# Attention in a transformer layer: the order of the batches' stages on all engines

## The chip, the cores and the metric

One core of one Trainium2 chip. The metric is the time of one execution on the device in microseconds (us), as the median of repeated runs. TensorE (PE) does matmuls and transposes, VectorE (DVE), ScalarE (ACT) and GpSimd (POOL) do the rest, and SyncE (SP) issues the transfers.

## The reference

Eight sequences of 256 tokens with 128 features go through one attention layer and one feed-forward layer with experts.

```
q,k,v = x@Wq+bq, x@Wk, x@Wv                 # 16 heads of 8 features
scores = q.k/sqrt(8) - slope[h]*position[k], causal
out    = softmax(scores) @ v ; x = layernorm(x + out@Wo + bo)
# then twice over: a router picks 2 of 6 experts, 2 shared experts,
# gated units silu(..)*.., down projection, rms norm; at the end a layernorm
```

## The kernel before, in words

Each engine has a queue of instructions whose order is written out by hand, and semaphores join the queues. After a start (loads, projections to q, k and v, maxima of batch 0), the attention runs over the eight sequences, called batches b = 0 to 7, from 35 to 152 us of the profiled execution. Then the feed-forward part runs in eight steps of 512 tokens to the end.

The softmax needs the row maxima ahead of the exponentials. So PE computes the scores twice: in one layout for the maxima, a batch ahead, and in another, with the negated maximum added as rows of the contraction, for the exponential. Short names for the stages that PE issues, for a batch b:

- **M0 to M11** of b+1, `scores_for_max` (L1244, L1246): a bank of 512 columns each; M0, M3, M6, M9 fill it with the causal mask over 512 columns, the others over 256. There are two banks. M(k) waits until DVE has reduced the bank of M(k-2) (L854, call it m(k-2)).
- **X** of b+1, `transpose_m` (L1288): needs all twelve maxima and their split into two parts on DVE (`split_m`, L861 and L863). ACT copies the result (`copy_m`, L685) and SP transfers it into the stack of q (L364), for the next batch's exponentials.
- **E0 to E3** of b, `scores_for_exp` (L1255, L1259): two halves, 1024 and 512 columns. ACT takes the exponential (`exps`, L669), two instructions, and POOL sets the forbidden half to zero (`causal_select`, L540 and L542). The halves of the banks are free for the next E when ACT has read them.
- **A0 to A3**, `product_with_v` (L1273, L1277): in four column tiles of 32. ACT copies each result (`copy_av`, L676).
- **T0, T1**, `transpose_o` (L1299), with `normalise` on DVE behind each (L869, L873); **N**, `transpose_norm` (L1305), copied by ACT (`copy_onT`, L732); **R**, `project` (L1311), the output projection; then `residual`, `moments`, `layernorm` on DVE with `rstd` on POOL between.

In steady state PE runs in batch b, from X(b) on (what isn't marked is of batch b for A and E, of b+1 for M, of b-1 for T, N and R):

A2(b-1) M0 A3(b-1) M1 M2 T0 E0 M3 M4 E1 M5 T1 A0 M6 M7 E2 N M8 M9 A1 M10 R M11 E3 X

DVE runs m0 to m11 with `layernorm(b-2)` behind m1, `normalise` behind m3 and m6, then `split_m(b+1)`, `residual(b-1)`, `moments(b-1)`. The last batch has no M and takes in the router's first work (`transposes`, `gates`, `route`, `weigh`, `weights_t`), and the feed-forward part's first matmuls surround what is left of batch 7.

Of the kernel before, what the change touches and what calls it, by code (L numbers as in the profile page):

```python
# [32 lines left out]
P = 128  # L33
B, S, D = 8, 256, 128
# [7 lines left out]
HU = H // U  # L42
# [7 lines left out]
WARM_FIRST, WARM_SPLITS, WARM_STACK, WARM_ROWS, WARM_LAST = 7, 3, 6, 10, 3  # L50
# [12 lines left out]
def program(nc, x, Wq, bq, Wk, Wv, Wo, bo, router_W, router_b, gate_bias, exp_Wup, exp_bup, exp_Wg, exp_bg,  # L63
# [3 lines left out]
    with ctx:  # L67
# [441 lines left out]
        def _(pool):  # L509
# [46 lines left out]

            def batch(b, p, first, last):
                if last:

                    pool.wait_ge(st_done, 8 * (B - 1))  # L560
                    pool.memset(w_tok_s[:].bitcast(F32), 0.0).then_inc(wtok_zero, 1)
                    for q in range(2):
                        pool.memset(w_t[q][:].bitcast(F32), 0.0).then_inc(wt_ready, 1)
                        pool.wait_ge(wt_ready, 2 * q + 1)
                        pool.memset(w_t[q][0:BIAS_ROWS, :].bitcast(F32), float(NS)).then_inc(wt_ready, 1)
                for u in range(U):
                    for half in range(2):
                        causal_select(4 * b + u, u % 2, half)
                    if b == 1:
                        x_with_bias(u)  # L570
                    if u == 1 and not last:
                        stage_v(b + 1, 1 - p)
                if not first:
                    rstd(b - 1)

# [3 lines left out]
            pool.wait_ge(v_copied, NG)  # L579
            batch(0, 0, True, False)  # L580
            for b in range(1, B - 1):
                batch(b, b % 2, False, False)
            batch(B - 1, 1, False, True)


# [43 lines left out]
        def _(act):  # L629
# [33 lines left out]

            def exps(n, r):
                for half, bank, lo, w in ((0, exp_bank0, 0, HU * S), (1, exp_bank1, HU * S, HU * P)):
                    act.wait_ge(st_done, 2 * n + half + 1)
                    if not half:
                        wait_from_1(act, av_done, n - 1)
                    act.activation(probs[r][:, lo:lo + w], bank, ACT.Exp).then_inc(exp_done, 1)  # L669
# [34 lines left out]
            def batch(b, p, first, last):  # L704

                if not first:
                    copy_av(b - 1, 1 - p, 3)
                if last:
                    high_part(0)
                exps(4 * b, 0)  # L710
                exps(4 * b + 1, 1)
                copy_av(b, p, 0)
                exps(4 * b + 2, 0)
                if last:
                    high_part(1)
                if not first:
                    copy_onT(b - 1)
                copy_av(b, p, 1)
                if last:
                    router_tanh(0)  # L720
                exps(4 * b + 3, 1)
                if last:
                    act.wait_ge(wt_ready, 4)
                    weights_t(0)
                if not last:
                    copy_m(b + 1)
                copy_av(b, p, 2)

# [42 lines left out]


            copy_av(B - 1, 1, 3)
            silu_of(0, 0)
# [24 lines left out]
        def _(dve):  # L799
# [168 lines left out]

            def batch(b, behind, last):


                for k in range(NBANK):
                    if not last:
                        maxima(b + 1, k)
                    if k == 1 and behind > 1:
                        if b == 2:

                            dve.wait_ge(rows_out[3], 16 * 3)
                        layernorm(b - 2)
                    if k == 2 and last:  # L980
                        low_part(0)
                    if k in (3, 6) and behind:
                        normalise(b - 1, k // 4)
                    if k == 5 and last:
                        route(0, 0, (0,))
                    if k == 10 and last:
                        route(0, 0, (1, 2))
                        low_part(1)
                        weigh(0)
                if not last:  # L990
                    split_m(b + 1)
                if behind:
                    residual(b - 1)
                    moments(b - 1)

# [17 lines left out]

            batch(0, 0, False)

            batch(1, 1, False)
            for b in range(2, B // 2):
                batch(b, 2, False)
            dve.wait_ge(fw_in, 16 * FW_REST)
# [7 lines left out]
            for b in range(B // 2, B - 1):  # L1027
                batch(b, 2, False)
            batch(B - 1, 2, True)

# [13 lines left out]

            route(1, 0, range(3))
            normalise(B - 1, 0)
            unit(0, 0)
# [123 lines left out]
        def _(pe):  # L1171
# [194 lines left out]

            def batch(b, p, first, last):


                def maxima(*ks):  # L1370
                    if not last:
                        for k in ks:
                            scores_for_max(b + 1, k)

                maxima(0)
                if last:
                    transposes(0)
                if not first:
                    product_with_v(b - 1, 1 - p, 3)
                maxima(1, 2)  # L1380
                if not first:
                    transpose_o(b - 1, 1 - p, 0)
                scores_for_exp(b, 0)
                if last:
                    keep_warm(WARM_LAST, ident_bf[:], 1)
                maxima(3, 4)
                scores_for_exp(b, 1)
                maxima(5)
                if last:
                    pe.wait_ge(rw_split, 5)  # L1390
                    gates(0)
                if not first:
                    transpose_o(b - 1, 1 - p, 1)
                product_with_v(b, p, 0)
                maxima(6, 7)
                scores_for_exp(b, 2)
                if last:
                    transposes(1)
                if not first:
                    transpose_norm(b - 1)  # L1400
                maxima(8, 9)
                product_with_v(b, p, 1)
                maxima(10)
                if not first:
                    project(b - 1)
                maxima(11)
                scores_for_exp(b, 3)
                if last:
                    weights_t(0)
                    gates(1)  # L1410
                if not last:
                    transpose_m(b + 1)
                product_with_v(b, p, 2)
# [42 lines left out]
            pe.wait_ge(o_loaded, 32)  # L1456
            for b in range(B):
                batch(b, b % 2, b == 0, b == B - 1)

# [8 lines left out]

            product_with_v(B - 1, 1, 3)

            pe.wait_ge(exp_done, 8 * B)
            gate(0, 0)
            transpose_o(B - 1, 1, 0)
            up(0, 0)
# [96 lines left out]
```

## Time and profile before

| | |
|---|---|
| median of 3 runs | 326.18 us (326.11 to 328.38) |
| the profiled execution | 325.63 us, of which 323.6 from the first to the last instruction |
| PE matmuls busy | 299.5 us, 93% of the span |
| DVE, ACT, POOL busy | 230.0, 146.9, 168.2 us |
| granted TensorE clock | 0.99 mean |

Busy PE includes the latency of matmuls that overlap, so it isn't a measure of the rate. The distance from one stage's first start to the next stage's start is used instead: it holds both the stage's cost and any wait of the next.

A row of a timeline has the start in us from the first instruction, the duration in us (of all merged instructions, when the count behind x is over 1), the engine, the line, the operation, output<-inputs with partitions x elements, the count, and in brackets the engine's idle time before it with what ended it. PEld is PE's loading of weights. A row of busy times by stretch has the stretch, its length, the busy us of PE, PEld, DVE, ACT and POOL with their instructions, the granted clock, the share of the DMA engines and GB/s.

### The profile page before, as it was taken

How to read it: one execution, taken by the hardware profiler on the slowest of the kernel's cores; microseconds unless marked ns; L12 is line 12 of the kernel's file. 1: busy time of each engine (PE TensorE's matmuls, PEld its weight loads, DVE VectorE, ACT ScalarE, POOL GpSimd, SP SyncE). 2: the span in 40 equal slices, each digit the busy share in tenths (PEclk: the TensorE clock that was granted, in tenths of full speed). 3: DMA queues.
4: the chain of work that ended last, by engine and by line, in shares of the span. 5: the costliest groups of instructions: out<-in, count | busy, mean ns of one | idle time of the engine just before them, and what ended most of it. 6: DMA issues, size and time to landing. Idle time of an engine off the chain costs nothing.

```text
span 323.6 us, 6326 instructions
## 1 busy us (share of the span) xinstructions
PE 299.5 (93%) x2224; PEld 237.9 (74%) x2240; DVE 230.0 (71%) x534; ACT 146.9 (45%) x297; POOL 168.2 (52%) x251
## 2 busy tenths in 40 slices
PE   7999899999989999999989999999999999999860
PEld 3867557576667666677788888888888888888650
DVE  4567766878787877859676496684966759677775
ACT  3633364544646555568433433635335352254200
POOL 4950165854536445474362574716546274583754
PEclk9999999999999999999999999999999999999995
DMA  6767594041323110000514050240603205042111
GB/s 187 232 204 235 172 354 141 3 131 32 105 28 93 55 48 7 2 5 5 194 47 151 2 192 4 59 140 4 195 2 110 87 4 195 2 148 81 34 32 32
DMA packets 27540, 30.38 MB, mean 94 GB/s; under 512 B 3026, under 2 KB 18998, under 8 KB 27510
## 3 DMA queue, kind: packets, MB, share of 16 engines
q1 hardware_dynamic: 27012, 29.75, 29.1%
q8 instruction: 18, 0.29, 0.4%
q10 hardware_dynamic: 498, 0.23, 0.3%
q14 instruction: 12, 0.10, 0.1%
HBM read 22.27 MB, written 7.50 MB: 92 GB/s over the span
## 4 chain that ended last, share of the span: by engine, by line
PE 67%; DVE 11%; issue 9%; POOL 8%; ACT 2%; DMA 1%; POOLq 0%; ACTq 0%; DVEq 0%
PE banks L1316 19%; PE banks L1363 11%; PE banks L1246 7%; POOL silu_w L610 5%; PE banks L1273 4%; PE banks L1244 4%; PE banks L1255 4%; DVE m_neg L854 3%; PE banks L1259 2%; PE banks L1299 2%; PE banks L1217 2%; PE banks L1277 2%; PE banks L1203 1%; DMA w_in<-in_L_attn_Wq_dram 1%; PE banks L1186 1%
## 5 line engine op out<-in xcount | busy, mean ns | idle before, releaser
L1316 PE MATMUL banks<-f_hi,up_gate 128*128 128x512 f32 x256 | 97.1, 417 | 2.5 <-DVE hid_w L1043 2.0
L854 DVE TENSOR_REDUCE m_neg<-banks 128x2 f32<-128x512 f32 (+1 forms) x96 | 64.5, 687 | 25.6 <-PE banks L1246 24.5
L610 POOL TENSOR_TENSOR silu_w<-silu,wb_sb 128x512 f32<-128x512 f32 x48 | 62.3, 1311 | 20.7 <-ACT silu L763 15.7
L763 ACT ACTIVATE silu<-banks,gate_b 128x512 f32<-128x512 f32 x64 | 43.6, 684 | 46.3 <-PE banks L1316 29.7
L669 ACT ACTIVATE probs<-banks 128x1024 f32<-128x1024 f32 x64 | 48.4, 808 | 34.2 <-PE banks L1255 34.2
L1043 DVE SCALAR_TENSOR_TENSOR hid_w<-banks,b_cols,silu_w 128x512 f32<-128x512 f32 x48 | 35.8, 746 | 36.2 <-POOL silu_w L610 34.0
L1316 PEld LDWEIGHTS banks<-f_hi,up_gate 128*128 128x128 f32 x256 | 48.2, 188 | 13.0 <-DVE hid_w L1043 4.2
L1363 PEld LDWEIGHTS banks<-down_w,hid_w 128*128 128x128 f32 x384 | 50.1, 191 | 5.7 <-DVE hid_w L1043 1.7
L1363 PE MATMUL banks<-down_w,hid_w 128*128 128x128 f32 x384 | 50.8, 275 | 1.3 <-DVE hid_w L1043 1.3
L1316 PE MATMUL banks<-f_lo,up_gate 128*128 128x512 f32 x128 | 50.0, 391 | 0.0
L540 POOL TENSOR_TENSOR step<-step 1x1 f32<-1x1 f32 x64 | 11.7, 183 | 67.6 <-ACT probs L669 67.6
L1246 PE MATMUL banks<-k_st,q_st 104*128 104x512 f32 x96 | 45.8, 514 | 0.0
L542 POOL TENSOR_SCALAR_AFFINE_SELECT probs<-probs 128x512 f32<-128x512 f32 x64 | 40.0, 625 | 0.0
L600 POOL TENSOR_TENSOR hid_sum<-hid_s 128x512 f32<-128x512 f32 x8 | 10.4, 1296 | 49.9 <-DVE hid_s L1043 49.9
L1244 PE MATMUL banks<-causal_bf,ident_bf 128*128 128x256 bf16 (+1 forms) x83 | 25.5, 307 | 1.7 <-DVE m_neg L854 1.7
L1316 PEld LDWEIGHTS banks<-f_lo,up_gate 128*128 128x128 f32 x128 | 24.4, 190 | 2.5
L1255 PE MATMUL banks<-q_st,k_st 112*128 112x256 f32 x128 | 21.9, 294 | 0.1
L1244 PEld LDWEIGHTS banks<-causal_bf,ident_bf 128*128 128x128 bf16 x96 | 9.3, 97 | 16.5 <-issue 9.4
L1255 PEld LDWEIGHTS banks<-q_st,k_st 112*128 112x128 f32 x128 | 18.4, 190 | 3.6 <-issue 2.7
L1273 PE MATMUL banks<-probs,v_st 128*32 128x256 f32 x256 | 20.4, 391 | 0.0
L676 ACT COPY o_t<-banks 128x256 f32<-128x256 f32 x32 | 12.0, 374 | 18.2 <-PE banks L1277 18.1
L1246 PEld LDWEIGHTS banks<-k_st,q_st 104*128 104x128 f32 x96 | 19.2, 200 | 0.1
(175 smaller groups left out, 477.4 us busy)
## 6 DMA issues: line engine op xcount, KB each, us to landing
wb_sb<-w_rows SPq DMA_DIRECT2D x48, 256.0 KB, 4.5
q_st<-qk_rows SPq DMA_DIRECT2D x8, 384.0 KB
k_st<-qk_rows SPq DMA_DIRECT2D x32, 96.0 KB
x_sb<-in_L_attn_x_dram SPq DMA_DIRECT2D x4, 256.0 KB, 4.2
qk_rows<-qk_parts SPq DMA_DIRECT2D x2, 512.0 KB, 3.2
qk_rows<-qk_parts SPq DMA_DIRECT2D x1, 1024.0 KB, 4.6
qk_rows<-xb_sb SPq DMA_DIRECT2D x1, 1024.0 KB, 4.8
qk_rows<-x SPq DMA_DIRECT2D x1, 1024.0 KB, 5.2
```

What stands on the lines that cost most here:

```text
L542: pool.affine_select(out=v, in_=v, compare_op=ALU.is_ge, fill=0.0, base=0, pattern=[[0, HU], [1, P]], channel_multiplier=-1).then_inc(sel_ ...
L610: pool.tensor_tensor(silu_w[e % 2][:], silu[e % 2][:], wb_sb[s % 2][:, e, :], ALU.mult).then_inc(silu_w_done, 1)
L669: act.activation(probs[r][:, lo:lo + w], bank, ACT.Exp).then_inc(exp_done, 1)
L763: act.activation(silu[u % 2][:], gate_bank[u % 2], ACT.Silu, bias=gate_b[:, weights_of(u):weights_of(u) + 1]).then_inc(silu_done, 1)
L854: dve.tensor_reduce(dst, max_bank[k % 2].rearrange("p (h k) -> p h k", h=heads), AX.X, ALU.max, negate=True).then_inc(max_done, 1)
L1043: dve.scalar_tensor_tensor(out=dst[:], in0=up_bank[u % 2], scalar=up_b, in1=factor[:], op0=ALU.add, op1=ALU.mult).then_inc(hid_done, 1)
L1244: pe.matmul(bank.rearrange("p (h k) -> p h k", h=heads)[:, :, width - P:width], ident_bf[:], causal_bf[:, 0:heads, :], start=True, stop=Fa ...
L1246: pe.matmul(bank.rearrange("p (h k) -> p h k", h=heads), q_st[p][0:ROWS_MAX, u, q0:q0 + P], k_st[p][0:ROWS_MAX, first:first + heads, 0:width],
L1255: last = pe.matmul(exp_bank0[:, S * j:S * j + S], k_st[p][0:ROWS_EXP, HU * u + j, 0:P], q_st[p][0:ROWS_EXP, u, :])
L1273: pe.matmul(av_bank[r][32 * j:32 * j + 32, :], v_st[p][:, 0, U * j + u, :], probs[r][:, S * j:S * j + S], start=True, stop=False, skip_gro ...
L1316: last = pe.matmul(bank, w, f[s % NF][:], start=(k == 0), stop=(k == 2))
L1363: last = pe.matmul(bank[:, P * t:P * t + P], tile[:, P * t:P * t + P], w, start=(first and opens), stop=last_one, skip_group_check=True)
```

## The change

The attention's order, in the names from above. PE, steady state, from X(b) on, is now

M0 M1 R(b-2) M2 M3 A2(b-1) A3(b-1) E0 M4 M5 T0 E1 M6 M7 T1 M8 M9 A0 A1 E2 N M10 M11 E3 X

DVE: m0 m1 `residual(b-2)` m2 m3 `moments(b-2)` m4 m5 `normalise` m6 m7 `normalise` m8 m9 `layernorm(b-2)` m10 m11 `split_m`. ACT: the exponential of E3 has `copy_m` between its two halves, and `copy_av` 0 and 1 stand behind the exponentials of E1, 2 and 3 at the start of the next batch. POOL: `rstd(b-2)` behind the selects of E0. No work is added or taken away; the projection of batch b-1 happens in batch b+1, and that of batch 5 so falls into the last batch. The last batch has an order of its own, with `gates(1)` ahead of E3, `weights_t(0)` behind it, and the first feed-forward gate ahead of A3(7).

```diff
@@ -566,21 +566,20 @@
                 for u in range(U):
                     for half in range(2):
                         causal_select(4 * b + u, u % 2, half)
+                    if u == 0 and b >= 2:
+                        rstd(b - 2)
                     if b == 1:
                         x_with_bias(u)
                     if u == 1 and not last:
                         stage_v(b + 1, 1 - p)
-                if not first:
-                    rstd(b - 1)
             pool.wait_ge(v_copied, 1)
             stage_v(0, 0)
             pool.wait_ge(o_loaded, 32)
             pool.wait_ge(v_copied, NG)
-            batch(0, 0, True, False)
-            for b in range(1, B - 1):
-                batch(b, b % 2, False, False)
-            batch(B - 1, 1, False, True)
+            for b in range(B):
+                batch(b, b % 2, b == B - 1)
+            rstd(B - 2)
             def rms(s):
@@ -661,8 +660,9 @@
                 copy_v(g, 3 * g + 2)
                 x_high(g + 2)
-            def exps(n, r):
-                for half, bank, lo, w in ((0, exp_bank0, 0, HU * S), (1, exp_bank1, HU * S, HU * P)):
+            def exps(n, r, halves=(0, 1)):
+                for half in halves:
+                    bank, lo, w = ((exp_bank0, 0, HU * S), (exp_bank1, HU * S, HU * P))[half]
                     act.wait_ge(st_done, 2 * n + half + 1)
                     if not half:
                         wait_from_1(act, av_done, n - 1)
@@ -703,28 +703,32 @@
             def batch(b, p, first, last):
-                if not first:
-                    copy_av(b - 1, 1 - p, 3)
                 if last:
                     high_part(0)
+                if not first:
+                    copy_av(b - 1, 1 - p, 2)
+                    copy_av(b - 1, 1 - p, 3)
                 exps(4 * b, 0)
                 exps(4 * b + 1, 1)
+                if last:
+                    high_part(1)
                 copy_av(b, p, 0)
+                if not last:
+                    copy_av(b, p, 1)
                 exps(4 * b + 2, 0)
                 if last:
-                    high_part(1)
+                    copy_av(b, p, 1)
                 if not first:
                     copy_onT(b - 1)
-                copy_av(b, p, 1)
                 if last:
                     router_tanh(0)
-                exps(4 * b + 3, 1)
-                if last:
+                    exps(4 * b + 3, 1)
                     act.wait_ge(wt_ready, 4)
                     weights_t(0)
-                if not last:
+                else:
+                    exps(4 * b + 3, 1, (0,))
                     copy_m(b + 1)
-                copy_av(b, p, 2)
+                    exps(4 * b + 3, 1, (1,))
             def copy_onT(b):
                 wait_from_1(act, onT_done, b + 1)
@@ -770,6 +774,7 @@
                 last.then_inc(ms_done, 1)
+            copy_av(B - 1, 1, 2)
             copy_av(B - 1, 1, 3)
             silu_of(0, 0)
             for s, (g, rnd) in enumerate(steps):
@@ -966,32 +971,36 @@
                 dve.wait_ge(router_done, ROUTER_STEPS * s + ROUTER_STEPS - 1)
                 dve.tensor_tensor(w_tok_s[:, :, E:2 * E], raw, w_tok_s[:, :, 0:E].bitcast(F32), ALU.subtract).then_inc(router_done, 1)
-            def batch(b, behind, last):
+            def batch(b, behind):
                 for k in range(NBANK):
-                    if not last:
-                        maxima(b + 1, k)
+                    maxima(b + 1, k)
                     if k == 1 and behind > 1:
+                        residual(b - 2)
+                    if k == 3 and behind > 1:
+                        moments(b - 2)
+                    if k in (5, 7) and behind:
+                        normalise(b - 1, (k - 5) // 2)
+                    if k == 9 and behind > 1:
                         if b == 2:
                             dve.wait_ge(rows_out[3], 16 * 3)
                         layernorm(b - 2)
-                    if k == 2 and last:
-                        low_part(0)
-                    if k in (3, 6) and behind:
-                        normalise(b - 1, k // 4)
-                    if k == 5 and last:
-                        route(0, 0, (0,))
-                    if k == 10 and last:
-                        route(0, 0, (1, 2))
-                        low_part(1)
-                        weigh(0)
-                if not last:
-                    split_m(b + 1)
-                if behind:
-                    residual(b - 1)
-                    moments(b - 1)
+                split_m(b + 1)
+            def last_batch(b):
+                residual(b - 2)
+                low_part(0)
+                moments(b - 2)
+                normalise(b - 1, 0)
+                route(0, 0, (0,))
+                normalise(b - 1, 1)
+                route(0, 0, (1, 2))
+                low_part(1)
+                layernorm(b - 2)
+                weigh(0)
             dve.wait_ge(fw_first, 16 * FW_FIRST)
@@ -1043,6 +1051,8 @@
                 dve.scalar_tensor_tensor(out=dst[:], in0=up_bank[u % 2], scalar=up_b, in1=factor[:], op0=ALU.add, op1=ALU.mult).then_inc(hid_done, 1)
             route(1, 0, range(3))
+            residual(B - 2)
+            moments(B - 2)
             normalise(B - 1, 0)
             unit(0, 0)
             normalise(B - 1, 1)
@@ -1364,52 +1374,60 @@
                 return last
-            def batch(b, p, first, last):
+            def batch(b, p, first):
                 def maxima(*ks):
-                    if not last:
-                        for k in ks:
-                            scores_for_max(b + 1, k)
-                maxima(0)
-                if last:
-                    transposes(0)
+                    for k in ks:
+                        scores_for_max(b + 1, k)
+                maxima(0, 1)
+                if b >= 2:
+                    project(b - 2)
+                maxima(2, 3)
                 if not first:
+                    product_with_v(b - 1, 1 - p, 2)
                     product_with_v(b - 1, 1 - p, 3)
-                maxima(1, 2)
+                scores_for_exp(b, 0)
+                maxima(4, 5)
                 if not first:
                     transpose_o(b - 1, 1 - p, 0)
-                scores_for_exp(b, 0)
-                if last:
-                    keep_warm(WARM_LAST, ident_bf[:], 1)
-                maxima(3, 4)
                 scores_for_exp(b, 1)
-                maxima(5)
-                if last:
-                    pe.wait_ge(rw_split, 5)
-                    gates(0)
+                maxima(6, 7)
                 if not first:
                     transpose_o(b - 1, 1 - p, 1)
+                maxima(8, 9)
                 product_with_v(b, p, 0)
-                maxima(6, 7)
+                product_with_v(b, p, 1)
                 scores_for_exp(b, 2)
-                if last:
-                    transposes(1)
                 if not first:
                     transpose_norm(b - 1)
-                maxima(8, 9)
+                maxima(10, 11)
+                scores_for_exp(b, 3)
+                transpose_m(b + 1)
+            def last_batch(b, p):
+                transposes(0)
+                project(b - 2)
+                product_with_v(b - 1, 1 - p, 2)
+                product_with_v(b - 1, 1 - p, 3)
+                scores_for_exp(b, 0)
+                keep_warm(WARM_LAST, ident_bf[:], 1)
+                transpose_o(b - 1, 1 - p, 0)
+                pe.wait_ge(rw_split, 5)
+                gates(0)
+                scores_for_exp(b, 1)
+                transpose_o(b - 1, 1 - p, 1)
+                transposes(1)
+                product_with_v(b, p, 0)
+                scores_for_exp(b, 2)
                 product_with_v(b, p, 1)
-                maxima(10)
-                if not first:
-                    project(b - 1)
-                maxima(11)
+                transpose_norm(b - 1)
+                gates(1)
                 scores_for_exp(b, 3)
-                if last:
-                    weights_t(0)
-                    gates(1)
-                if not last:
-                    transpose_m(b + 1)
+                weights_t(0)
+                project(b - 1)
                 product_with_v(b, p, 2)
@@ -1466,10 +1485,9 @@
                 wait_from_1(pe, hid_done, N * s + NS + e + 1)
                 down(s, s % 2, hid_w[e % 3], down_w[:, e, :], False, e == E - 1).then_inc(down_done, 1)
-            product_with_v(B - 1, 1, 3)
             pe.wait_ge(exp_done, 8 * B)
             gate(0, 0)
+            product_with_v(B - 1, 1, 3)
             transpose_o(B - 1, 1, 0)
             up(0, 0)
             transpose_o(B - 1, 1, 1)
```

## Rows read from the trace of the kernel before

**Rows 1.** Timeline of PE: X of batches 1, 5 and 7.
```profile
46.99 0.39 PE L1288 MATMUL banks<-ident,m_split 128*32 128x128 f32 x2 [0.59 <-DVE m_split L863]
...
106.71 0.39 PE L1288 MATMUL banks<-ident,m_split 128*32 128x128 f32 x2 [0.35 <-DVE m_split L863]
...
135.66 0.39 PE L1288 MATMUL banks<-ident,m_split 128*32 128x128 f32 x2 [0.36 <-DVE m_split L863]
135.99 0.64 PE L1273 MATMUL banks<-probs,v_st 128*32 128x256 f32 x8
```

**Rows 2.** Timeline of PE, batch 5: T0, E0 and the start of M3.
```profile
109.88 0.60 PE L1299 MATMUL banks<-ident,o_t 128*128 128x128 f32 x4
110.23 0.72 PE L1255 MATMUL banks<-q_st,k_st 112*128 112x256 f32 x4
110.79 0.56 PE L1259 MATMUL banks<-q_st,k_st 112*128 112x128 f32 x4
111.19 0.39 PE L1244 MATMUL banks<-causal_bf,ident_bf 128*128 128x512 bf16 x1
```

**Rows 3.** Timeline of PE, batch 5: from E2's second half to X.
```profile
116.08 0.56 PE L1259 MATMUL banks<-q_st,k_st 112*128 112x128 f32 x4
116.68 0.44 PE L1305 MATMUL banks<-ident,o_norm 128*128 128x128 f32 x2
116.95 0.27 PE L1244 MATMUL banks<-causal_bf,ident_bf 128*128 128x256 bf16 x1
...
117.31 0.39 PE L1244 MATMUL banks<-causal_bf,ident_bf 128*128 128x512 bf16 x1
...
117.86 0.64 PE L1273 MATMUL banks<-probs,v_st 128*32 128x256 f32 x8
...
118.65 0.28 PE L1244 MATMUL banks<-causal_bf,ident_bf 128*128 128x256 bf16 x1
...
119.02 0.61 PE L1311 MATMUL banks<-wo,o_norm_t 128*128 128x128 f32 x4
119.46 0.27 PE L1244 MATMUL banks<-causal_bf,ident_bf 128*128 128x256 bf16 x1
...
120.28 0.56 PE L1259 MATMUL banks<-q_st,k_st 112*128 112x128 f32 x4
121.19 0.39 PE L1288 MATMUL banks<-ident,m_split 128*32 128x128 f32 x2 [0.35 <-DVE m_split L863]
```

**Rows 4.** Timeline of PE, batch 0: M0 and M2.
```profile
35.30 0.39 PE L1244 MATMUL banks<-causal_bf,ident_bf 128*128 128x512 bf16 x1
...
36.70 0.28 PE L1244 MATMUL banks<-causal_bf,ident_bf 128*128 128x256 bf16 x1 [0.42 <-DVE m_neg L854]
```

**Rows 5.** Timeline of DVE: reduces in batches 0 and 4, and one m11.
```profile
35.95 2.00 DVE L854 TENSOR_REDUCE m_neg<-banks 128x4 f32<-128x512 f32 x3 [0.71 <-PE banks L1246]
...
94.29 1.28 DVE L854 TENSOR_REDUCE m_neg<-banks 128x4 f32<-128x512 f32 x2
...
105.52 0.69 DVE L854 TENSOR_REDUCE m_neg<-banks 128x2 f32<-128x512 f32 x1
```

**Rows 6.** Timeline of PE, last batch: A2(7) and A3(7), one behind the other.
```profile
150.57 0.64 PE L1273 MATMUL banks<-probs,v_st 128*32 128x256 f32 x8
...
151.25 0.61 PE L1273 MATMUL banks<-probs,v_st 128*32 128x256 f32 x8
```

**Rows 7.** Timelines of ACT and POOL: exponentials of E0, and a select that belongs to them.
```profile
110.99 1.51 ACT L669 ACTIVATE probs<-banks 128x1024 f32<-128x1024 f32 x2 [1.33 <-PE banks L1255]
...
112.23 0.63 POOL L542 TENSOR_SCALAR_AFFINE_SELECT probs<-probs 128x512 f32<-128x512 f32 x1
```

**Rows 8.** Busy time of the engines in one stretch, the last batch.
```profile
135.70:152.00 16.30, 14.84 (x174) 11.18 (x175) 11.93 (x41) 11.31 (x22) 11.08 (x27) 1.00 0.02 5
```

**Rows 9.** Timeline of DVE, last batch: the first routing's start, and low_part.
```profile
143.03 0.18 DVE L925 TENSOR_TENSOR g_part<-banks,rout_b 128x24 f32<-128x24 f32 x1 [2.67 <-PE banks L1349]
...
148.00 0.68 DVE L904 TENSOR_TENSOR f_lo<-banks,f_hi 128x512 fp32r<-128x512 f32 x1
```

More of the change, by code:

```diff
@@ L555, in x_with_bias, with batch @@
                                    bo_all[:].rearrange("p (o d) -> p o d", o=1).broadcast_to((P, GT, D)), ALU.add).then_inc(xb_ready, 1)
-            def batch(b, p, first, last):
+            def batch(b, p, last):
                 if last:
@@ L1012, in _ @@
             qk_low(3)
-            batch(0, 0, False)
-            batch(1, 1, False)
+            batch(0, 0)
+            batch(1, 1)
             for b in range(2, B // 2):
-                batch(b, 2, False)
+                batch(b, 2)
             dve.wait_ge(fw_in, 16 * FW_REST)
@@ L1027, in _ @@
             for b in range(B // 2, B - 1):
-                batch(b, 2, False)
-            batch(B - 1, 2, True)
+                batch(b, 2)
+            last_batch(B - 1)
             def unit(s, u):
@@ L1364, in down @@
                 return last
-            def batch(b, p, first, last):
+            def batch(b, p, first):
                 def maxima(*ks):
-                    if not last:
-                        for k in ks:
-                            scores_for_max(b + 1, k)
-                maxima(0)
-                if last:
-                    transposes(0)
+                    for k in ks:
[4 more added lines that the diff above has]
+                maxima(2, 3)
@@ L1456, in _ @@
             pe.wait_ge(o_loaded, 32)
-            for b in range(B):
-                batch(b, b % 2, b == 0, b == B - 1)
+            for b in range(B - 1):
+                batch(b, b % 2, b == 0)
+            last_batch(B - 1, 1)
             def up(s, u):
```

## The prediction

> **What bounds the kernel now.** I read the table of busy times first, then PE's timeline of the attention, then those of DVE, ACT and POOL beside it. The reader is to see that PE has something to do nearly all the time, with DVE at 230.0 of 323.6 us the next, so that a reordering can only win what PE waits, or what its stages cost in one order and not in another. So the timeline of PE decides, read as steps from start to start. From X(1) at 46.99 to X(7) at 135.66 six batches take 88.67 us [rows 1]. Batch 5 takes 121.19 - 106.71 = 14.48 [rows 1, 3]; the mean of the six is 14.78, because two of them lose more on PE's wait for DVE at their start, and I compare with the sum.
>
> **Prices of the stages**, as steps: T 0.35, E behind a T 0.96 (0.56 + 0.40) [rows 2]. N 0.27, an M with the mask over 256 columns 0.36, an M over 512 columns ahead of a product 0.55, a product ahead of an M 0.79, R 0.44 [rows 3]. X 0.33 [rows 1]. Two products in a row: the first costs 0.68 [rows 6], so a pair saves 0.11, twice a batch.
>
> **The waits of now.** E2's second half lasts 116.68 - 116.08 = 0.60 where E0's lasts 0.40 [rows 2, 3]: N waits 0.20 for `normalise`. E3's second half lasts 121.19 - 120.28 = 0.91 [rows 3]: X waits 0.51, for the chain M11, m11, split. That chain is 121.19 - 119.46 = 1.73 from M11 on, and from the start of an m11 it is 106.71 - 105.52 = 1.19 [rows 1, 3, 5]; so 0.54, say 0.55, lies between an M's start and its reduce.
>
> **Where DVE sets the pace.** M2 starts 36.70 - 35.30 = 1.40 behind M0 [rows 4], since its bank must be reduced. Two reduces in a row take 1.28, one takes 0.69, so the next follows 0.60 behind [rows 5]. Hence M3 can't start sooner than 1.40 + 0.60 = 2.00 behind M0, and from M10 to X, when both stand together, it is 0.55 + 0.60 + 1.19 = 2.34. These two distances are what the new order has to be measured by.
>
> **The new steady batch**, stretch by stretch:
> - X to M0: 0.33.
> - M0 M1 R M2 to M3: PE's own steps are about 0.47 + 0.36 + 0.44 + 0.36 = 1.63 (0.47 for M0 is an estimate, 0.55 less the 0.08 that I put on the entry into a product). Bound by the reduces: 2.00, with `residual` behind m1 hidden, as m2 then still has until M4.
> - M3 A2 A3 E0 M4 M5 T0 E1 to M6: 0.55 + 0.68 + 0.79 + 0.96 + 0.36 + 0.36 + 0.35 + 0.96 = 5.01. No reduce is late here: m0 to m3, `residual` and `moments` are over before M4 has run. `moments` no longer stands ahead of m0. E1 follows E0 by 2.03; ACT starts 0.76 behind E0 and needs 1.51 for both halves [rows 2, 7], so the first bank is free at some 1.8 and the second before its half of E1. No wait.
> - M6 M7 T1 M8 to M9: own steps 1.54, bound by the reduces 2.00 again.
> - M9 A0 A1 E2 N to M10: 0.55 + 0.68 + 0.79 + 0.96 + 0.27 = 3.25. `normalise` is done by then, so N's 0.20 goes. `layernorm` lies in the time of the two products.
> - M10 M11 E3 to X: PE's own steps are 0.36 for M10, 120.28 - 119.46 = 0.82 for M11 and E3's first half, and 0.40 for its second [rows 2, 3], together 1.58; bound 2.34. The wait of X grows from 0.51 to 0.76, since nothing stands between M10 and M11 any more. That is the edit which speaks most against the change.
>
> Sum 0.33 + 2.00 + 5.01 + 2.00 + 3.25 + 2.34 = 14.93, of which waits 0.37 + 0.46 + 0.76 = 1.59. Six batches 89.58, against 88.67: **+0.9**. The two slow starts of now are in that difference: DVE's extra work there comes to lie ahead of m0, beside X and M0, and costs nothing in the new order.
>
> **What is hidden.** The chain from X over ACT's `copy_m` and SP's transfers to E0 has 110.23 - 106.71 = 3.52 today, with no wait [rows 1, 2]; it gets 0.33 + 2.00 + 0.55 + 0.68 + 0.79 = 4.35, and `copy_m` isn't later, for it now stands ahead of the second half of the exponential. That half ends some 0.6 later, and its select (0.63, [rows 7]) with it, some 2.2 behind X; A3 reaches it at 3.6. For A1: E1's exponentials end 0.76 + 1.51 = 2.27 behind E1, the selects by about 3.5, and A1's second half comes at 0.96 + 2.00 + 0.55 + 0.68 + 0.45 = 4.6. If these covers were gone, each late select would cost its whole delay, for PE has nothing else ahead. R one batch later costs nothing of itself, as its reader `layernorm` has slack until the router wants the tokens.
>
> **Batch 0** has no T, N, R: 2.00 + (0.55 + 0.96 + 0.36 + 0.36 + 0.96 and about 0.15 for the bank of E1, 3.34) + 2.00 + (0.55 + 0.68 + 0.79 + 0.96 = 2.98) + 2.34 = 12.66, against 46.99 - 35.30 = 11.69 [rows 1, 4]: **+1.0**.
>
> **The last batch** gets R(5), 0.44. Its stretch now has 16.30 - 14.84 = 1.46 of idle PE [rows 8]. Bounds: +0.4 if no wait goes, and -1.0 if all do. Order by order some go (E3 and `weights_t` stand further from what they need, and a feed-forward gate covers the selects ahead of A3(7)) and others come (`gates(1)` ahead of E3 waits for `low_part(1)`, which stands behind the first routing on DVE). I take **-0.3**, the middle.
>
> Sum: 0.9 + 1.0 - 0.3 = +1.6 on the profiled execution's 325.63, which gives 327.2. The median of the runs is 0.55 above it, so the forecast is **327.7**. Unknown costs: 0.04 either way on each of the 21 stretches bound by reduces (0.8), up to 0.1 more on each of the 13 E's behind a product, a place for which I took the price behind a T (1.3), and the ends of the last batch (0.7 either way). That is 326.2 to 330.5.
>
> **A rule.** Entering and leaving products in column tiles costs in the rows 0.11 for a leave and an entry together [rows 3, 6]. The Trainium skill, TensorEngine Tiling (Array Packing), Key Properties, says that a change of tiling mode drains TensorE. By that rule the eight changes of a batch become four, and each of the two pairs gives back more than its own 0.11.
>
> **The rivals.**
> - **Each change of the tile shape costs a full drain.** If each of the four changes that go were worth 0.11, and not each pair of them, the batch would be 0.22 shorter, seven times 1.5 us: 326.2. It is for this that an M ahead of a product takes 0.55 and one ahead of an M about 0.47. Against: what the gaps save inside a stretch bound by the reduces is lost in it. The page named above is the source of this rival's mechanism.
> - **The reduces don't hold PE back.** If the three waits per batch didn't form, the batch would take 14.93 - 1.59 = 13.34, and the time would be 327.7 - 7 x 1.59 = 316.6; with half of them 322.1. For: DVE is freed of `residual` and `moments` at the start, and the scores stand sooner. Against: M2 waited on m0 though nothing else was before it [rows 4, 5], and 1.40, 2.00 and 2.34 are sums of an M and reduces only, which the new order doesn't shorten.
> - **Slower: the first routing holds the last batch.** `gates(1)` now stands ahead of E3, the last exponentials and so the first gate, which needs them all. It waits for `low_part(1)`, which came 148.00 + 0.68 - 143.03 = 5.65 behind the routing's first operation [rows 9]. In the new order PE has E1, T1, four transposes of tokens, A0, E2, A1 and N in that time, 0.96 + 0.35 + 0.35 + 0.79 + 0.96 + 0.79 + 0.27 = 4.47, so a wait of 1.2 opens if the routing is as slow as today. With 0.8 more, which the wait hands on to `weights_t(0)` and the first routing's results, it is 327.7 + 2.0 = 329.7. It decides from a delay of 1.7 on.
>
> **How the numbers follow.** The forecast's case 0.55; the drains 0.15; waits that don't form 0.12, of which most reach under 322.9; the slower case 0.18. A measurement of this kernel tells about 1% (3.3 us) from no change: that is 322.9 and 329.4. So faster 0.11, within 0.68, slower 0.21. The range 323.8 to 330.8 takes in the first two cases and most of the last.
>
> **What would show it.** Right: steady X to X of 14.8 to 15.0 with PE idle ahead of X some 0.7 for `m_split`, and idle or long steps ahead of M3 and M9 for `m_neg`; no wait ahead of N; in pairs, 0.68 from product to product. Wrong: X to X under 14.5, M3 nearer than 1.9 behind M0, a wait ahead of a product for a select or ahead of E0 for a transfer, or a granted clock under 1.00 in the attention.

## The result, and the profile after

The changed kernel takes 332.24 us (median of 4, 330.88 to 333.70) against 327.05 us of the kernel before beside it: ratio 1.0153, 95% interval 1.0118 to 1.0187. On another chip the same kernel took 330.94 against 326.32, ratio 1.0138 (1.0110 to 1.0166). It is slower by 1.4 to 1.5%, 4.6 to 5.2 us, where 327.7 (+1.6) was forecast and 330.8 was the range's end. The start ahead of the attention also varies by 1 us from one execution to another: X(0) came at 32.78 in the profiled run of before, at 33.84 and 32.73 in two of after. So what follows is read from X to X.

PE's timeline of batch 1 after the change, with the other X's. Lines 1254 and 1256 are the scores for maxima, 1269 is E's second half, 1298 is X:

```profile
49.35 0.39 PE L1298 MATMUL banks<-ident,m_split 128*32 128x128 f32 x2 [0.67 <-DVE m_split L868]
49.59 0.38 PE L1254 MATMUL banks<-causal_bf,ident_bf 128*128 128x512 bf16 x1
...
51.59 0.39 PE L1254 MATMUL banks<-causal_bf,ident_bf 128*128 128x512 bf16 x1
...
56.58 0.39 PE L1254 MATMUL banks<-causal_bf,ident_bf 128*128 128x512 bf16 x1
...
58.59 0.39 PE L1254 MATMUL banks<-causal_bf,ident_bf 128*128 128x512 bf16 x1
...
61.80 0.27 PE L1254 MATMUL banks<-causal_bf,ident_bf 128*128 128x256 bf16 x1
...
63.08 0.56 PE L1269 MATMUL banks<-q_st,k_st 112*128 112x128 f32 x4
66.27 0.61 PE L1298 MATMUL banks<-ident,m_split 128*32 128x128 f32 x2 [2.62 <-DVE m_split L868]
...
83.63 0.40 PE L1298 MATMUL banks<-ident,m_split 128*32 128x128 f32 x2 [0.66 <-DVE m_split L868]
98.58 0.40 PE L1298 MATMUL banks<-ident,m_split 128*32 128x128 f32 x2 [0.67 <-DVE m_split L868]
...
143.60 0.40 PE L1298 MATMUL banks<-ident,m_split 128*32 128x128 f32 x2 [0.66 <-DVE m_split L868]
```

Against [rows 1]: the six batches from X(1) to X(7) take 94.25 us, where they took 88.67. Batch 3 takes 98.58 - 83.63 = 14.95, and the later ones 14.96 to 15.09; the steady batch of before took 14.48. Batch 1 takes 16.92 and batch 2 17.36. Inside batch 1 the stretches are those of the forecast: X to M0 0.24, M0 to M3 2.00, M3 to M6 4.99, M6 to M9 2.01, M9 to M10 3.21. Only the last one isn't: M10 to X is 4.47, and PE stands idle for 2.62 us.

What DVE and GpSimd do there. DVE first, then GpSimd (POOL), both of the kernel after:

```profile
62.34 1.29 DVE L859 TENSOR_REDUCE m_neg<-banks 128x2 f32<-128x512 f32 x2 [2.12 <-PE banks L1256]
63.66 2.32 DVE L866 CAST m_split<-m_neg 128x32 fp32r<-128x32 f32 x1
66.02 0.19 DVE L868 TENSOR_TENSOR m_split<-m_neg,m_split 128x32 fp32r<-128x32 f32 x1
```

```profile
62.61 0.63 POOL L542 TENSOR_SCALAR_AFFINE_SELECT probs<-probs 128x512 f32<-128x512 f32 x1
63.21 0.19 POOL L540 TENSOR_TENSOR step<-step 1x1 f32<-1x1 f32 x1
63.35 0.63 POOL L542 TENSOR_SCALAR_AFFINE_SELECT probs<-probs 128x512 f32<-128x512 f32 x1
63.96 1.25 POOL L554 TENSOR_TENSOR xb_sb<-x_sb,bo_all 128x512 f32<-128x512 f32 x1
65.18 0.18 POOL L540 TENSOR_TENSOR step<-step 1x1 f32<-1x1 f32 x1
65.32 0.63 POOL L542 TENSOR_SCALAR_AFFINE_SELECT probs<-probs 128x512 f32<-128x512 f32 x1
```

The copy of 32 numbers per partition, the first half of `split_m`, lasts 2.32 us. It starts in the middle of GpSimd's work and ends at 65.98, when GpSimd's string of select, addition (`x_with_bias`) and select ends, at 65.95. The Trainium skill, SBUF — State Buffer, Who interferes with whom, says that copies and casts on VectorE can take a pair of SBUF ports that they share with GpSimd, and that the one that comes second is fully blocked. This case agrees that the copy stood still: it ends 0.03 us behind GpSimd's string. But it was held past the end of three big operations on GpSimd, the rest of a select, the addition and a select, not of one. The rows show that the copy was held and for how long; that it was the ports that held it is the reason of the Trainium skill, which no run here tests by itself.

The stretches X(1) to X(2), X(2) to X(3), X(3) to X(4) of after, as busy times by stretch (columns as in rows 8):

```profile
49.35:66.27 16.92, 13.70 (x133) 9.44 (x133) 11.16 (x18) 8.17 (x15) 10.84 (x22) 0.98 0.25 77
66.27:83.63 17.36, 16.62 (x136) 11.47 (x137) 11.01 (x26) 8.17 (x14) 7.57 (x17) 0.83 0.27 76
83.63:98.58 14.95, 14.12 (x137) 10.00 (x137) 10.73 (x28) 8.18 (x15) 7.06 (x18) 1.00 0.30 67
```

Behind the idle time the mean granted clock is 0.83 in batch 2, and 1.00 again in batch 3. So for part of batch 2 PE runs at the lower of its two levels, 1.2 instead of 2.4 GHz; a score of 512 columns there takes 0.99 instead of 0.58 to 0.59:

```profile
66.74 0.99 PE L1256 MATMUL banks<-k_st,q_st 104*128 104x512 f32 x1
...
68.19 1.06 PE L1321 MATMUL banks<-wo,o_norm_t 128*128 128x128 f32 x4
```

The same kind of meeting was in the trace of before, at another place. There the variance of `moments` ran into a select and GpSimd's addition, with 1.98 us where it takes 0.73 in most batches and 0.17 undisturbed, and M2 waited 0.85 us. Rows of the kernel before, of DVE, of POOL and of PE:

```profile
62.76 1.98 DVE L894 TENSOR_SCALAR var<-mv 128x2 f32<-128x2 f32 x1
```

```profile
62.85 0.62 POOL L542 TENSOR_SCALAR_AFFINE_SELECT probs<-probs 128x512 f32<-128x512 f32 x1
63.45 1.26 POOL L554 TENSOR_TENSOR xb_sb<-x_sb,bo_all 128x512 f32<-128x512 f32 x1
```

```profile
65.39 0.28 PE L1244 MATMUL banks<-causal_bf,ident_bf 128*128 128x256 bf16 x1 [0.85 <-DVE m_neg L854]
```

### The profile page after: what moved, and what is told of

Its sections match the earlier page's. It is cut to its first block, busy times and chain, and to the rows that moved or that the text cites. A ratio compares the mean times of both kernels' runs of the same rounds, so it can differ in the third digit from the quotient of the medians.

```text
span 331.2 us, 6342 instructions
## 1 busy us (share of the span) xinstructions
PE 302.8 (91%) x2240; PEld 240.6 (73%) x2240; DVE 227.0 (69%) x534; ACT 148.0 (45%) x297; POOL 168.7 (51%) x251
## 4 chain that ended last, share of the span: by engine, by line
PE 63%; DVE 11%; issue 9%; POOL 8%; SPq 5%; ACT 1%; DMA 1%; POOLq 0%; DVEq 0%
PE banks L1326 19%; PE banks L1373 11%; DVE m_neg L859 7%; POOL silu_w L609 5%; PE banks L1283 5%; PE banks L1256 5%; PE banks L1265 5%; PE banks L1254 4%; PE banks L1269 3%; PE banks L1287 2%; DVE m_split L866 2%; PE banks L1309 1%; PE banks L1359 1%; PE banks L1366 1%; PE banks L1341 1%
## 5 line engine op out<-in xcount | busy, mean ns | idle before, releaser
L859 DVE TENSOR_REDUCE m_neg<-banks 128x2 f32<-128x512 f32 (+1 forms) x96 | 62.4, 686 | 35.1 <-PE banks L1256 34.8
L669 ACT ACTIVATE probs<-banks 128x1024 f32<-128x1024 f32 x64 | 49.1, 807 | 15.9 <-PE banks L1265 15.0
L1256 PE MATMUL banks<-k_st,q_st 104*128 104x512 f32 x96 | 47.0, 529 | 0.0
L1254 PE MATMUL banks<-causal_bf,ident_bf 128*128 128x256 bf16 (+1 forms) x96 | 31.3, 326 | 3.2 <-DVE m_neg L859 1.3
L1265 PE MATMUL banks<-q_st,k_st 112*128 112x256 f32 x128 | 23.2, 304 | 0.2
L1265 PEld LDWEIGHTS banks<-q_st,k_st 112*128 112x128 f32 x128 | 17.2, 189 | 4.7 <-issue 4.5
```

What stands on the lines that cost most here:

```text
L859: dve.tensor_reduce(dst, max_bank[k % 2].rearrange("p (h k) -> p h k", h=heads), AX.X, ALU.max, negate=True).then_inc(max_done, 1)
L1254: pe.matmul(bank.rearrange("p (h k) -> p h k", h=heads)[:, :, width - P:width], ident_bf[:], causal_bf[:, 0:heads, :], start=True, stop=Fa ...
L1256: pe.matmul(bank.rearrange("p (h k) -> p h k", h=heads), q_st[p][0:ROWS_MAX, u, q0:q0 + P], k_st[p][0:ROWS_MAX, first:first + heads, 0:width],
L1265: last = pe.matmul(exp_bank0[:, S * j:S * j + S], k_st[p][0:ROWS_EXP, HU * u + j, 0:P], q_st[p][0:ROWS_EXP, u, :])
```

## The experiments

Each was timed beside the kernel before, on the same chip; rows with the same time of the kernel before are of one chip, so only these can be compared in us with each other. Times are medians.

| kernel | us | before beside it | ratio (95%) | steady X to X |
|---|---|---|---|---|
| the changed kernel | 332.24 | 327.05 | 1.0153 (1.0118 to 1.0187) | 14.95 |
| after_again | 330.94 | 326.32 | 1.0138 (1.0110 to 1.0166) | 14.95 |
| after_warm | 330.02 | 326.37 | 1.0115 (1.0095 to 1.0134) | 14.95 |
| after_xb | 328.17 | 326.37 | 1.0063 (1.0042 to 1.0084) | 14.94 |
| after_tail | 326.22 | 326.06 | 1.0004 (0.9995 to 1.0013) | 14.72 |
| after_gaps | 322.08 | 326.06 | 0.9869 (0.9848 to 0.9890) | 14.15 |
| after_best | 322.07 | 326.06 | 0.9867 (0.9853 to 0.9882) | 14.15 |
| before_pair | 325.77 | 326.37 | 0.9985 (0.9975 to 0.9995) | 14.34 |
| before_xb | 325.34 | 326.37 | 0.9959 (0.9944 to 0.9975) | 14.48 |
| before_pair_xb | 324.20 | 326.06 | 0.9936 (0.9921 to 0.9951) | 14.33 |

**after_xb: GpSimd's additions spread.** In GpSimd's `batch`, of the changed kernel:

```diff
-                    if b == 1:
-                        x_with_bias(u)
+                    if u == 1 and 1 <= b <= NG:
+                        x_with_bias(b - 1)
```

Expected: 

> The new order as it is, but GpSimd adds the output bias to x once in each of batches 1 to 4 (behind the selects of the second group of heads), not four times in batch 1. Nothing is left out. Theory A (GpSimd's string of additions at the end of batch 1 blocks the copy in split_m, 2.32 us instead of 0.36 to 0.59, PE idles 2.62 us and the clock falls behind it): from X(1) to X(2) about 14.9 instead of 16.92, from X(2) to X(3) about 14.95 instead of 17.36, clock 1.00 in both, the time 4 us under the new kernel's, some 327.5 to 328.5. Rival B (the loss in batches 1 and 2 is of the order itself, or of transfers that share these batches): X to X stays at 16.9 and 17.4, time 331 to 333.

Measured: X(1) to X(2) 14.94, X(2) to X(3) 14.93, 328.17 us. DVE's copy ahead of X(2), and the two X's, first DVE and then PE:

```profile
62.95 0.35 DVE L866 CAST m_split<-m_neg 128x32 fp32r<-128x32 f32 x1
```

```profile
63.58 0.39 PE L1298 MATMUL banks<-ident,m_split 128*32 128x128 f32 x2 [0.66 <-DVE m_split L868]
78.51 0.39 PE L1298 MATMUL banks<-ident,m_split 128*32 128x128 f32 x2 [0.66 <-DVE m_split L868]
```

Both losses are gone with the one edit, on an engine that never was the bound. 1.8 us over the kernel before are left. That is not yet the price of the order itself, for the kernel before has a meeting of its own, which before_xb below takes away: with the additions spread in both, the new order takes 328.17 and the old one 325.34 on the same chip, so the order itself costs 2.8 us.

**after_warm: the idle time filled.** In PE's `batch`, of the changed kernel, with GpSimd as it was:

```diff
                 scores_for_exp(b, 3)
+                if b == 1:
+                    for _ in range(22):
+                        pe.matmul(banks[:, 5, S:2 * S], ident_bf[:], causal_bf[:, 0:2, :].rearrange("p n k -> p (n k)"))
                 transpose_m(b + 1)
```

Expected: 

> The new order with 22 idle matmuls of 256 columns ahead of X in batch 1 alone, in an unused half of a bank, so that PE is busy while it waits for split_m; they compute nothing that is used. Theory A (the stall and the clock are two costs, the second following from PE's idle time): X(1) to X(2) stays at about 16.9, X(2) to X(3) goes from 17.36 to about 15.0 at a clock of 1.00, the time 2 to 2.5 us under the new kernel's, 329 to 330.5. Rival (the clock falls for another reason, or batch 2 is slow for its waits): batch 2 stays at 17.4, time 331 to 333.

Measured: X(1) to X(2) 16.90, X(2) to X(3) 14.95, 330.02 us. PE's timeline, from the added matmuls (L1409) to the next X:

```profile
62.25 2.58 PE L1409 MATMUL banks<-causal_bf,ident_bf 128*128 128x256 bf16 x22
65.02 0.39 PE L1298 MATMUL banks<-ident,m_split 128*32 128x128 f32 x2 [0.20 <-DVE m_split L868]
65.25 0.38 PE L1254 MATMUL banks<-causal_bf,ident_bf 128*128 128x512 bf16 x1
65.28 0.58 PE L1256 MATMUL banks<-k_st,q_st 104*128 104x512 f32 x1
...
79.97 0.40 PE L1298 MATMUL banks<-ident,m_split 128*32 128x128 f32 x2 [0.67 <-DVE m_split L868]
```

The copy still lasts 2.31 us and X is as late, but M0 behind it runs at full rate. So the two losses are two: 1.95 us of waiting, and the clock, which falls behind idle time and doesn't fall when PE is kept busy.

**after_again: the changed kernel once more.**

Expected: 

> The changed kernel again, unaltered, to see whether its two costs in batches 1 and 2 are there in another profile and how much they move. Theory (the blocked copy comes with the order, the fall of the clock follows from the idle time behind it): X(1) to X(2) 16.9 again, X(2) to X(3) between 15.0 and 17.4 with a granted clock under 1.00, the time 330.5 to 333. Rival (the first profile caught an accident): both at 14.95 and 328.

Measured: X(1) to X(2) 16.89, X(2) to X(3) 16.10, at a granted clock of 0.89 over 16 us. The wait is the same to 0.03 us; the clock's part was 2.41 us in the first profile and 1.15 here, and the mean clocks of all eight executions lie between 0.980 and 0.990. It is a cost with a spread of its own.

**before_xb: the same edit in the kernel before.** 

Expected: 

> The kernel before with the same spreading of GpSimd's additions. There the blocked operation is the variance of batch 0 (1.98 us instead of 0.17 to 0.73) ahead of the reduces of batch 2. Theory: X(1) to X(2) stays near 14.5, X(2) to X(3) goes from 15.50 to 14.5, so 0.9 to 1.1 us less, 325.0 to 325.5 in the same state as 326.18. Rival (it isn't the additions): no change.

Measured: X(2) to X(3) 14.49 instead of 15.50, 325.34 us, 1.03 under the kernel before. The variance is 0.74 us there:

```profile
62.87 0.74 DVE L894 TENSOR_SCALAR var<-mv 128x2 f32<-128x2 f32 x1
```

```profile
61.68 0.39 PE L1288 MATMUL banks<-ident,m_split 128*32 128x128 f32 x2 [0.35 <-DVE m_split L863]
76.17 0.39 PE L1288 MATMUL banks<-ident,m_split 128*32 128x128 f32 x2 [0.35 <-DVE m_split L863]
```

So the meeting cost the old order 1.0 us too. There the variance took 1.24 us more than its usual 0.74, and M2's slack hid some of it; in the new order the copy takes 1.96 more than its usual 0.36, ahead of X, which has no slack, and batch 1 takes 1.97 more.

**before_pair: one pair of products alone.** In the kernel before, A2 of the batch before is taken from the end of `batch` to stand between M0 and A3:

```diff
                 maxima(0)
...
                 if not first:
+                    product_with_v(b - 1, 1 - p, 2)
                     product_with_v(b - 1, 1 - p, 3)
...
                 if not last:
                     transpose_m(b + 1)
-                product_with_v(b, p, 2)
+                if last:
+                    product_with_v(b, p, 2)
```

Expected: 

> The kernel before with one part of the change alone: A2 of batch b-1 goes behind M0 and so directly ahead of A3, from batch 1 on. Theory (a pair saves 0.11 of a product, and no wait comes up): X to X 14.37 instead of 14.48 in the steady batches, 0.8 us in all. Rival (each change of the tile shape costs a drain of its own, up to 0.1 more): X to X 14.25 or less. Rival (M0 earlier doesn't help, the reduce of M0 still waits for moments on DVE): the saving is lost in a wait of M2 and nothing changes.

Measured: X to X 14.34, 325.77 us, 0.6 less. PE's timeline in batch 5, X, M0, A2, A3, M1 and the next X:

```profile
106.62 0.39 PE L1288 MATMUL banks<-ident,m_split 128*32 128x128 f32 x2 [0.35 <-DVE m_split L863]
106.85 0.38 PE L1244 MATMUL banks<-causal_bf,ident_bf 128*128 128x512 bf16 x1
...
107.39 0.64 PE L1273 MATMUL banks<-probs,v_st 128*32 128x256 f32 x8
...
108.07 0.61 PE L1273 MATMUL banks<-probs,v_st 128*32 128x256 f32 x8
...
108.93 0.28 PE L1244 MATMUL banks<-causal_bf,ident_bf 128*128 128x256 bf16 x1
...
120.95 0.39 PE L1288 MATMUL banks<-ident,m_split 128*32 128x128 f32 x2 [0.35 <-DVE m_split L863]
```

From A2 to A3 is 0.68, as in [rows 6]. The pair saves 0.14 in all: the 0.11 of the product and 0.03 more. The rival of a full drain at each change wanted 0.23. The saving is there in four batches only. In batches 2 and 4 X to X is 15.49 and 15.12 where it was 15.50 and 15.13: there M2 waits for DVE, as the second rival has it, and what PE saves ahead of M2 is lost in that wait. Four times 0.14 is the 0.6 us.

**before_pair_xb: both.**

Expected: 

> The kernel before with the pair A2 A3 and the additions spread, each of which was run alone. Theory (the two don't touch each other): the sum of both, 0.6 and 1.0 us, 324.7. Rival (the pair makes M0 and its reduce earlier, so part of the second gain is in the first): 325.3.

Measured: 324.20 us, 1.86 under the kernel before. The two gains alone were 0.60 and 1.03; their sum, 1.63, lies within the interval of what both bring together (0.9921 to 0.9951, which is 1.6 to 2.6 us).

**after_tail: M10 and M11 sooner.** In PE's `batch`, on top of after_xb:

```diff
                 product_with_v(b, p, 1)
+                maxima(10, 11)
                 scores_for_exp(b, 2)
                 if not first:
                     transpose_norm(b - 1)
-                maxima(10, 11)
                 scores_for_exp(b, 3)
```

Expected: 

> The new order with the additions spread as before, and one edit more: M10 and M11 stand directly behind the pair A0 A1, ahead of E2 and N, so that E2, N and E3 cover their reduces. Theory (the stretch from M10 to X is bound by two reduces and the split, 2.34 us and 0.16 for the blocked copy, and PE's own steps there are 1.58): the wait of X, 0.7 to 0.8, goes; own steps of 0.36 + 0.36 + 0.96 + 0.27 + 0.96 = 2.9 cover it; X to X 14.2 instead of 14.94, seven times 0.75 us, 5 us less than after_xb: about 323. Rival (the wait comes back elsewhere, for layernorm now stands ahead of m10 when M10 is ready, or X waits for something else): X to X 14.6 or more, 326.

Measured: X to X 14.72, 326.22 us, 0.16 over the kernel before where after_xb is 1.80 over: 1.6 us less, where 5 were expected. The wait of X is gone, and another stands in its place. PE's timeline, E2, N, E3, X:

```profile
89.16 0.64 PE L1265 MATMUL banks<-q_st,k_st 112*128 112x256 f32 x4
...
90.04 0.41 PE L1315 MATMUL banks<-ident,o_norm 128*128 128x128 f32 x2
91.01 0.72 PE L1265 MATMUL banks<-q_st,k_st 112*128 112x256 f32 x4 [0.56 <-ACT probs L669]
...
91.96 0.38 PE L1298 MATMUL banks<-ident,m_split 128*32 128x128 f32 x2
```

With only N between E2 and E3, E3 waits for ACT to read the bank of E2: two E's can't start nearer than 1.85 us to each other. M10 and M11 had been the cover of that. The theory of X's wait holds, but the expectation forgot the next limit behind it. The rival's number came (14.6 or more, 326), by a wait of E3, which neither of its two reasons named.

**after_gaps: the pairs as covers of the reduces.** On top of after_xb:

```diff
-                maxima(2, 3)
                 if not first:
                     product_with_v(b - 1, 1 - p, 2)
                     product_with_v(b - 1, 1 - p, 3)
+                maxima(2, 3)
                 scores_for_exp(b, 0)
...
-                maxima(8, 9)
                 product_with_v(b, p, 0)
                 product_with_v(b, p, 1)
+                maxima(8, 9)
```

Expected: 

> The new order with the additions spread, and each pair of products moved into the gap between four scores for maxima: M0 M1 R A2 A3 M2 M3 and M6 M7 T1 A0 A1 M8 M9. Theory (M0 to M3 and M6 to M9 are bound by the reduces at 2.00 each, 0.37 and 0.46 more than PE's own steps): X to X 14.1 instead of 14.94, some 5.5 us less in all: about 322.5. Rival (A1 or A3 then waits for GpSimd's selects, which it reaches 1.3 us sooner): X to X 14.6 and a wait ahead of a product.

Measured: X to X 14.15, 322.08 us, faster than both kernels: 3.98 under the kernel before where after_xb is 1.80 over, so 5.8 less, where 5.5 were expected.

```profile
75.88 0.39 PE L1298 MATMUL banks<-ident,m_split 128*32 128x128 f32 x2 [0.65 <-DVE m_split L868]
90.03 0.39 PE L1298 MATMUL banks<-ident,m_split 128*32 128x128 f32 x2 [0.66 <-DVE m_split L868]
```

0.79 less per batch, 0.83 expected. Over after_xb nothing but the place of two pairs was changed: with the products between M1 and M2 and between M7 and M8, the reduces run while PE works, and the only wait that PE has left between these two X's is the one ahead of X.

**after_best: N in the wait of X.** On top of after_gaps, M10 and M11 stand ahead of N instead of behind it.

Expected: 

> As after_gaps, and M10 and M11 ahead of N, so that N lies in the wait of X too. Theory: what is left of the waits is 0.4 to 0.55 ahead of X; X to X 13.8, 1.14 under after_xb, 8 us less in all: about 320, faster than both kernels. Rival (DVE's queue, 10.9 us of work in 13.8, makes M10 and M11 late): X to X 14.1.

Measured: X to X 14.15, 322.07 us: no gain over after_gaps. E2, M10, E3 and X on PE, then the copy on DVE and the select on POOL that it meets:

```profile
85.64 0.64 PE L1265 MATMUL banks<-q_st,k_st 112*128 112x256 f32 x4
...
86.51 0.28 PE L1254 MATMUL banks<-causal_bf,ident_bf 128*128 128x256 bf16 x1
...
87.49 0.71 PE L1265 MATMUL banks<-q_st,k_st 112*128 112x256 f32 x4
...
89.25 0.39 PE L1298 MATMUL banks<-ident,m_split 128*32 128x128 f32 x2 [0.66 <-DVE m_split L868]
```

```profile
88.40 0.57 DVE L866 CAST m_split<-m_neg 128x32 fp32r<-128x32 f32 x1
```

```profile
88.31 0.62 POOL L542 TENSOR_SCALAR_AFFINE_SELECT probs<-probs 128x512 f32<-128x512 f32 x1
```

From M10 to X it is now 2.74, where it was 2.50 in after_gaps (and 2.34 in the forecast): M10 comes 0.24 us sooner, but the copy now meets nearly the whole select of E2 and takes 0.57, where it takes 0.35 in after_gaps. In both kernels the copy ends with that select, 3.33 us behind the start of E2. So the select sets when X can start, and an earlier M10 wins nothing. The rival's 14.1 came, but not by a late M10: its reduce isn't held up by DVE's queue. Whether a split that doesn't touch the shared ports would bring the rest was not tried.

## Why the prediction was wrong

- **The steady batch: right in its sum.** 14.93 forecast, 14.95 measured (14.94 without the additions), and by its stretches 0.24, 2.00, 4.99, 2.01, 3.21 and 2.50 for 0.33, 2.00, 5.01, 2.00, 3.25 and 2.34. The last was 0.16 too small, since the copy in `split_m` meets a select in most batches and takes 0.36 instead of 0.18, and the first 0.09 too large. That the sum came within 0.02 is in part luck, as these errors cancel.
- **The sum over six batches: wrong, and this is the step that failed.** "Six batches 89.58" took the steady batch for all six; 94.25 were measured, and 92.95 in the second profile. The 4.67 and 3.37 over the forecast are the 1.94 to 1.97 of batch 1 and the clock's 2.41 or 1.15 in batch 2, and some 0.3 in the others together. The prediction read both slow batches of the old order as PE's wait for DVE's extra work, and held that in the new order this work comes to lie ahead of m0 and costs nothing. For batch 4 (15.13, 0.65 over the steady batch) that was nearly right. The extra work is a string of small operations for the router behind the variance; in the new order it still stands ahead of m0, and batch 4 takes 15.09, 0.14 over the steady batch. That this work makes the 0.65 is read from the rows; no run takes it away, and spreading the additions leaves it (15.12 in before_xb). Two rows of DVE, before, the string's first operation and the reduces that wait behind it:

```profile
93.42 0.16 DVE L1020 CAST rout_parts<-rout_w 128x12 fp32r<-128x12 f32 x1
...
94.29 1.28 DVE L854 TENSOR_REDUCE m_neg<-banks 128x4 f32<-128x512 f32 x2
```

  For batch 2 (15.50, 1.02 over) it was wrong. There the extra time was no further work of DVE. It was one operation of DVE blocked by GpSimd, and the reordering put the copy ahead of X in its place. The row with 1.98 us was in the trace, and a maximum that is over eleven times the minimum of a line should have been explained before it was summed away.
- **From the sum to the time.** The first profiled execution took 333.17 where 327.2 was the sum. Of these 6.0 us, 4.7 are the six batches, 1.1 the later X(0) and 0.3 batch 0.
- **What is hidden.** GpSimd's additions weren't costed at all, since the diff doesn't touch their place. But the change moved DVE's operations past them.
- **The clock.** It was listed only as a sign of being wrong. PE's longest wait in the attention before was 0.85 us, so no row of before could show what the clock does behind 2.6.
- **Batch 0: too small.** +1.0 forecast, 15.51 - 14.21 = +1.30 measured from X(0) to X(1), with a copy of 0.58 in it.
- **The last batch: near.** -0.3 forecast, as the middle between two bounds, so its closeness is in part luck; from X(7) to the end it is 187.6 and 187.4 us in the two profiles of after, and 187.9 before. The slower rival, the first routing, didn't come.
- **The rivals.** The reduces do hold PE back, as after_gaps shows by laying the products between them. The drains at each change of the tile shape are not worth 0.11 each: the two changes that go in before_pair save 0.14 together.
- With the meeting taken away from the new order alone, the change costs 1.8 us (after_xb), near the forecast's +1.6, which had also counted the old order's slow batch 2 as a gain. With it taken away from both, the order costs 2.8 us.

## What to carry to other kernels

Write down the distances that another engine's chain forces between two stages (here 2.00 from M0 to M3, 2.34 from M10 to X, 1.85 from E to E) and lay long stages of the bounding engine into just these gaps: with the additions spread, the same pairs of products gave a kernel 0.6% slower than before in one place and 1.3% faster in the other. When an order on VectorE is changed, look where GpSimd is busy, above all for a short operation on the critical path that can be blocked; the cheapest repair may be to move GpSimd's work. Look at the largest duration of each line, not at its mean, before using a batch as typical.

## What the runs showed of the hardware

- A 128x32 copy on VectorE, SBUF to SBUF, lasted 0.18 us free, 0.35 to 0.58 when it met one select of GpSimd, and 2.32 when it met a select, an addition and a select in a row (2.31 in two further profiles). It did not get in between them. A variance of 128x2 took 0.17 free, 0.73 beside one select and 1.98 beside a select and an addition.
- The reduce from PSUM took 0.67 to 0.69 us in every case, beside the same work of GpSimd too.
- After 2.62 us of idle PE the granted clock fell, after idle times of 0.66 (each batch, in the same kernel) it didn't, and where 22 added matmuls left only 0.20 idle it didn't either. The low stretch cost 2.41 us in one profile and 1.15 in another.
